# The loop over the attention stage's time steps, written out in straight line

**Trace summary.** The page is one execution under the profiler, slowest core; times in us unless marked ns, Lnnn a source line. Parts: engine busy times, 40 slices in busy tenths (PEclk is TensorE's granted clock), DMA queues, the critical chain, the costliest instruction groups (busy, mean ns, idle before and its releaser), DMA issues.

```text
span 5573.7 us, 148198 instructions
## 1 busy us (share of the span) xinstructions
PE 5338.1 (96%) x39556; PEld 4864.5 (87%) x39557; DVE 2176.1 (39%) x5031; ACT 1947.1 (35%) x3966; POOL 3190.3 (57%) x2320
## 2 busy tenths in 40 slices
PE   7999999999949999999999999999999999999998
PEld 6888888888849999999999999999999999999998
DVE  5777777777752222222222222222222222222222
ACT  3333333333313333333333333333333333333333
POOL 4677776777755555545555555555555555555554
PEclk9999999999969999999999999999999999999999
DMA  2111011111114555555555555555555555555554
GB/s 83 36 36 33 28 36 36 36 36 36 32 62 103 116 115 109 107 124 108 117 113 111 114 116 109 105 121 111 106 122 110 107 122 109 108 107 123 109 110 104
DMA packets 258622, 505.27 MB, mean 91 GB/s; under 512 B 118434, under 2 KB 118691, under 8 KB 249700
## 3 DMA queue, kind: packets, MB, share of 16 engines
q0 software_dynamic: 138640, 287.15, 28.6%
q1 hardware_dynamic: 119764, 214.89, 11.8%
HBM read 320.40 MB, written 181.48 MB: 90 GB/s over the span
## 4 chain that ended last, share of the span: by engine, by line
PE 68%; DMA 1%; issue 0%; POOL 0%; POOLq 0%; ACT 0%; ACTq 0%; SPq 0%; DVE 0%
PE bank L1603 21%; PE bank L1605 20%; PE bank L1604 20%; PE bank L1597 4%; PE bank L1624 3%; DMA out<-y,slot_b 1%; DMA slot_b<-slots 0%; DMA raw<-in_w_experts 0%; POOL wlo L1401 0%; DMA xg<-h_rows,slot_b 0%; POOL out L1494 0%; POOLq L1501 0%; ACT whi L1529 0%; DVE wlo L1401 0%; ACTq L1536 0%
## 5 line engine op out<-in xcount | busy, mean ns | idle before, releaser
L1603 PE MATMUL bank<-whi,xhi 128*128 x4352 | 1514.4, 348 | 16.3 <-issue 9.5
L1604 PE MATMUL bank<-wlo,xhi 128*128 x4352 | 1467.6, 337 | 0.0
L1605 PE MATMUL bank<-whi,xlo 128*128 x4352 | 1467.4, 337 | 0.0
L1494 POOL DMA_INDIRECT out<-y,slot_b x544 | 859.6, 1580 | 923.1 <-DMA out<-y,slot_b 675.3
L1487 POOL DMA_INDIRECT xg<-h_rows,slot_b x549 | 545.2, 993 | 883.8 <-DMA slot_b<-slots 294.8
L1416 DVE TENSOR_TENSOR hm<-sg,bank 128x384 f32<-128x384 f32 x544 | 301.5, 554 | 1617.4 <-ACT sg L1555 1617.4
L1603 PEld LDWEIGHTS bank<-whi,xhi 128*128 128x128 f32 x4352 | 817.5, 188 | 40.7 <-issue 39.8
L1604 PEld LDWEIGHTS bank<-wlo,xhi 128*128 128x128 f32 x4352 | 818.5, 188 | 0.0
L1605 PEld LDWEIGHTS bank<-whi,xlo 128*128 128x128 f32 x4352 | 816.6, 188 | 0.0
L1421 DVE TENSOR_TENSOR hlo<-bank,hhi 128x384 fp32r<-128x384 f32 x544 | 303.4, 558 | 1306.2 <-ACT hhi L1560 1306.2
L1566 ACT ACTIVATE y<-bank,slot_b 128x512 f32<-128x512 f32 x544 | 374.4, 688 | 1109.6 <-PE bank L1605 977.8
(11 more groups left out here) (213 smaller groups left out, 7543.1 us busy)
## 6 DMA issues: line engine op xcount, KB each, us to landing
raw<-in_w_experts SPq DMA_DIRECT2D x66, 2304.0 KB, 10.1
x<-in_x SPq DMA_DIRECT2D x66, 256.0 KB, 2.7
out<-x SPq DMA_DIRECT2D x64, 256.0 KB, 4.1
h_rows<-h SPq DMA_DIRECT2D x64, 256.0 KB, 2.0
slot_b<-slots SPq DMA_DIRECT2D x549, 1.0 KB, 1.7
xg<-h_rows,slot_b POOLq DMA_INDIRECT x549, 3.9
out<-y,slot_b POOLq DMA_INDIRECT x544, 4.8
slots<-pay,posi POOLq DMA_INDIRECT x512, 2.1
```

Source lines behind the costliest of these rows:

```text
L1494: pool.indirect_dma_start(out_d, bass.IndirectOffsetOnAxis(ap=slot_b[:, j, 0:1], axis=0), y[:, j % 4, :], None, compute_op=ALU.add).then_i ...
L1603: nc.tensor.matmul(out, hi, w_hi[:, bass.ds(at, width)], start=start, stop=False)
L1604: nc.tensor.matmul(out, hi, w_lo[:, bass.ds(at, width)], start=False, stop=False)
L1605: return nc.tensor.matmul(out, lo, w_hi[:, bass.ds(at, width)], start=False, stop=stop)
```

**Starting point.**

| what | us |
|---|---|
| kernel before, median of 3 runs | 5569.84 |
| lowest and highest | 5568.28, 5572.82 |
| the profiled execution | 5575.74 |
| its span in the profile | 5573.7 |
| PE busy in the span | 5338.1 |
| mean granted TensorE clock in the span | 0.981 |

**Computes.**

```python
x = L0_attn_out                                   # (4, 2048, 512) f32
x = x + attn(layernorm(x), W_write, W_read, W_beta, decay)
x = x + experts(layernorm(x), gate_w, w_gate, w_up, w_down)

def attn(x, ...):
    k = x / norm(x, per head)
    v = x @ W_write.T
    beta = sigmoid(x @ W_beta.T)
    ...                                           # per chunk: A = inverse of a triangular matrix
    def step(S, inp):                             # the state S is carried along the sequence
        attn = tril((k_i @ k_i.T) * L)
        v_new = v_i - kcd_i @ S
        o_i = (k_i * de) @ S + attn @ v_new
        S_new = chunk_total_decay * S + (k_i * dw).T @ v_new
        return S_new, o_i
    ...
    return x + o @ W_read.T
```

**Patch.** The three parts of `run` (three steps written out, a loop over steps 3 to 14, two steps written out) become one Python loop over all steps, so that every engine's program holds each step once, with constants in every wait.

```diff
@@ -301,13 +301,7 @@
         def run(engine, slot):
 
             slot(-1, 1)
-            for t in range(3):
-                slot(t, 0)
-                slot(t, 1)
-            with engine.Fori(3, STEPS - 1) as t:
-                slot(t, 0)
-                slot(t, 1)
-            for t in (STEPS - 1, STEPS):
+            for t in range(STEPS + 1):
                 slot(t, 0)
                 slot(t, 1)
             slot(STEPS + 1, 0)
```

**After the run.** The kernel now needs 0.73% less time.

| | median us (lowest to highest) | ratio to before, 95% interval |
|---|---|---|
| before | 5571.33 (5568.28 to 5575.98), 4 runs | |
| after | 5531.55 (5525.77 to 5534.72), 4 runs | 0.9927 (0.9910 to 0.9944) |

The change makes the kernel 39.8 us faster, 0.7%. The profiled executions have spans of 5573.7 us before and 5529.0 us after, 44.7 us apart.

What follows compares the result with a forecast made beforehand. The prediction took TensorE to bound the attention stage, the only one affected. Savings of 42 us idle time and 12 us clock, 54 us in all, from 5,574 us gave 5,516 us, range 5,492 to 5,545.

Steps and rivals of the forecast that it cites:

- The cause: Looped attention steps: ten waits of 4.1 us with cause issue ahead of corner_m are TensorE's jump back; the change removes them.
- Register arithmetic: Attention loop, engines other than TensorE: their register arithmetic goes too, but they have slack; no size given.
- The idle time, 42 us: TensorE at the attention loop's twelve joints, eleven jumps back and the exit: 12 x (4.1 - 0.6) = 42 us saved.
- The clock, 12 us: TensorE's granted clock in the twelve looped steps: fewer dips after jumps, 35 us at most, counted as 12.
- The sum: Attention stage alone, expert stage untouched: idle time and clock together save 54 us.
- The check by rate: Matmuls per 100 us in attention: 1,194 straight against mean 1,130 looped, 5.4% slower, 64 us over twelve steps at most.
- New code: Straight-line attention code is read once, without stalls; rival: fetch stalls twice a step, 49 us more, 5,619 us; slower 0.04.

**Why the prediction was right in direction and range, and which terms were off.**

The main cause of the measured gain is TensorE's jump back to the head of the loop over time steps. In the kernel before its branch takes a median of 4.35 us, eleven times, and leaves TensorE idle for 45.4 us; the same branch takes 45 to 56 ns on the other engines. TensorE is the busiest engine of that stage and had only small waits otherwise, so nothing hid it. With the loop left on TensorE alone the kernel was as slow as before (ratio 1.0007, 0.9998 to 1.0017); with TensorE alone in straight line the ratio was 0.9909 (0.9893 to 0.9926), at least the whole gain of the change (0.9927, 0.9910 to 0.9944). The jump is long because the body is: with two groups of tiles in place of one in a pass of the expert stage's loop, TensorE's jump there went from 0.22 to 3.96 us, and the loop's code, which had not been fetched again before, was fetched in every pass.

**The cause.** The prediction took the ten waits with cause issue, 4.1 us each, for the jump back, and said that the change removes them. Right: they were 45.4 us in the twelve looped steps before and none after. But it counted twelve such places, with the loop's exit as one, and there are eleven: at the exit the branch is not taken and lasts 82 ns. This is 3.5 us of its 42.

**Register arithmetic.** The prediction gave it no price, as the other engines have slack. For the other engines this is shown: with constants on these four and TensorE's loop kept, nothing was gained (1.0007). TensorE's own arithmetic was in no run removed by itself. What speaks against a price is that with two steps in one pass, where 765 of its 801 register operations in the twelve steps stayed and eleven jumps became five, the idle time with cause issue fell from 45.4 to 22.9 us and the time to 5551.89 us (ratio 0.9953, 0.9938 to 0.9968). A loop of one pass with all twelve steps (0.9938, 0.9921 to 0.9954) does not tell the two apart, as no register operation besides the loop's own was left in it.

**The idle time, 42 us.** This term was too large. Measured it was 28.6 us: 84.3 us of idle time in the twelve steps before, 55.7 after. Of the 45.4 us of jumps, 6.2 us came back as the ordinary short wait for ScalarE ahead of the same matmul, which the prediction had taken off. Another 11.9 us came back as a wait that it had not: TensorE for the tile that VectorE transposes, from 3.6 us (8 times) to 15.5 us (24 times). During a jump VectorE went on working while GpSimd had nothing to do. In one jump of the kernel before, GpSimd was idle for 6.32 us, and VectorE's comparison for the one-hot of the chosen experts took 0.68 us:

```profile
848.20 0.68 DVE L837 TENSOR_TENSOR hit<-cst,tidf 128x512 f32<-128x512 f32 x1
```

```profile
851.73 1.04 POOL L443 TENSOR_TENSOR U<-attnT,beta 128x512 f32<-128x512 f32 x1 [6.32 <-PE bank L1036]
```

Without the pauses the same instruction runs beside GpSimd, and its median goes from 682 to 864 ns. Before, in 305 to 1,440 us, then after:

```profile
L837 DVE TENSOR_TENSOR hit<-cst,tidf x48: 648/682/1484, 308.6 to 1436.4; 128x512 f32<-128x512 f32 x48
```

```profile
L831 DVE TENSOR_TENSOR hit<-cst,tidf x48: 680/864/1368, 304.9 to 1398.7; 128x512 f32<-128x512 f32 x48
```

Counted over the trace between 301 and 1,440 us: this instruction and the product that follows it on the same tile took 0.66 to 0.68 us on average where no GpSimd operation other than its indirect DMAs overlapped them (45 of 95 before, 24 of 96 after), and 0.97 to 1.15 us where one did. That VectorE was busy 20.5 us longer after the change, with as many instructions, is measured; that this is what made TensorE wait for the transposed tile is argued, since no run took the overlap away alone. The Trainium skill, in "SBUF — State Buffer", section "SBUF: two separate sides", says that VectorE and GpSimd arbitrate for one shared pair of ports, which is held for a whole instruction, and counts a VectorE operation with two inputs in SBUF among those that need it while GpSimd's operation reads SBUF. These two are such operations, and that they take 0.3 to 0.5 us longer beside GpSimd agrees with it.

**The clock, 12 us.** This is the term that failed by most. The prediction expected the clock to give back part of 35 us. Dips did become fewer and shorter, a little (mean 0.96 before, 0.97 after in the twelve steps; in the trace's clock records 14 dips with 88.8 us at the lower level before, 13 with 68.3 after), but busy time fell by 1.5 us only. One reason: a dip that belongs to a jump is partly spent while TensorE stands still anyway, where a low clock costs nothing. That was so for 14.3 of the 88.8 us and for none of the 68.3, so TensorE worked at the lower level for 6.2 us less. Before the change one dip began at 747.5 us and TensorE stood still until 750.1. The other is that straight-line steps dip too, after idle time far shorter than a jump: the clock was 0.69 and 0.63 in two windows of 5 us that followed one in which TensorE was busy 4.07 us.

**The sum.** 54 us were predicted, and the twelve steps gave 30.1. The medians differ by 39.8 us, the two profiled executions by 44.7. Of these 44.7, 4.1 us lie in the steps ahead of the loop and 10.5 in the expert stage, whose code is the same in both. In the profiles of the four kernels run to test the cause the part behind the attention stage took 3956 to 3969 us, and its length did not follow what had been changed (3969 with TensorE alone looped, 3956 with two steps in one pass, 3967 before). So single executions differ there by about 10 us, and it stays open whether the change has any share in it. That the measured time came nearer to the prediction than the twelve steps did is owed in part to this.

**The check by rate.** The prediction compared matmuls in fixed windows of 100 us and got up to 64 us. Such windows hold unequal shares of a step: after the change one held 1,163 of them and another 1,177, though the kernel had no loop left. Windows cut at the same event in both kernels gave 30.1 us.

**New code.** That straight-line code is fetched without stalls held: TensorE's instruction queue moved 95 packets in 400 to 1,400 us, where it had moved 112 with the loop, and no wait of TensorE with cause issue above 0.2 us was left between 300 and 1,500 us.

**What to carry to other kernels.**

Read a loop's own line in the trace and look at the branch on each engine: a wait with cause issue ahead of the first matmul of a body is the jump, and it matters on the engine that bounds the stage, here TensorE alone. On the other engines look also at the time from the branch to the queue's next instruction, as the branch's own row can stay short. Keep TensorE's body short or write it out: 940 records per pass cost 0.22 us a jump, 1,877 and more cost about 4 us and a lower clock behind it, so partial unrolling can make a kernel slower (here from 5560 to 5740 and 5748 us). Writing the expert loop out in full was not tried. Do not count a removed pause at its full length: the other engines caught up in it, and here 18 of 45 us came back.

**What the runs showed of the hardware that was not expected.**

- The price of a taken branch on TensorE hangs on the length of the loop's body and sets in at once: median 0.22 us with 940 instruction records in a pass, 3.96 with 1,877, 3.82 with 2,813, 4.35 with 2,369 (the attention loop), 4.42 with 4,732 (two steps in one pass).
- The other engines pay it too, but not in the branch's row, which stays under 0.08 us: it stands between the branch and the next instruction of the same queue. This time is 0.13 to 0.28 us in the loops of the kernel before, with up to 315 records in a pass on VectorE, 214 on ScalarE, 144 on GpSimd and 127 on SyncE, and still so with 244 on GpSimd. Its median is 2.8 us with 617 on VectorE, 2.7, 3.2 and 2.9 with 336, 417 and 623 on ScalarE, 3.4 and 4.3 with 274 and 409 on GpSimd, 2.4 and 2.7 with 252 and 377 on SyncE. One jump of VectorE with two steps in one pass:

```profile
L307 DVEq COMPARE_BRANCH  x1: 72/72/72, 468.3 to 468.3; - x1
L307 DVEq FUSED_REGOPS  x1: 186/186/186, 471.5 to 471.5; - x1
```

- In the one jump of TensorE looked at in detail, one packet of its instruction queue, 16 KB, started 1.75 us after the branch had begun and landed 1.4 us before it ended; the window of the jump shows it among the stores to DRAM:

```profile
q1 hardware_dynamic: 432, 0.79, 57.1%
q8 instruction: 1, 0.02, 1.4%
```

- The Trainium skill, in "Runtime: NRT & Kernel Launch", section "Instruction fetch mechanics", says that a taken branch whose target has left the engine's small instruction memory must fetch the target's page before it goes on. It puts that memory at 2,048 instructions for TensorE and 512 for the other engines. The rule agrees with the traces: TensorE's jump is short in the loop in which its instruction queue moves nothing and long in those in which it does, and the other engines' long jumps stand only in loops during which the second instruction queue moves packets. The lengths agree less well, and the measurement decides: 1,877 records were already too many on TensorE, 336 on ScalarE, 274 on GpSimd and 252 on SyncE.
- With the jumps gone, one kernel had a mean clock of 0.99 over the twelve steps and another 0.97, with nearly the same idle time (53.8 and 55.7 us), and of the 20.9 us by which their steps differ 19.0 are busy time. What decides on a dip in these steps is open.
